# Cross-attention and routed experts on one core: the step from attention to experts rewritten

## The edit

The program is unrolled, without loops over groups. The parameters arrive transposed and repeated in one array, and w1 arrives expert by expert. Rows are scattered by rank to an area of token rows per expert, as soon as their group is placed. The areas' first 384 places per expert are set to zero at the start. After two groups each expert's first tile of 128 places is closed; eight early tiles, one per expert, read them as plain blocks. Later tokens begin behind that tile, and 11 late tiles are in the main path; eight more stand behind a condition. A row carries its token number for the scatter to the output. Router weights, centred and multiplied by the gain and by the output projection, are eight further columns of the output product (`woZ`), so that the logits come without the transposes of the normalised rows. Reciprocal roots are a power on GpSimd, sums of squares come from ScalarE, the mask is looked at on ScalarE, and ScalarE also copies `actT` and normalises the rows of a tile. The products with zeros remain only at the start.

```diff
-    TILES = (TOKENS + E * (P - 1)) // P
-    MAIN = (TOKENS + E * P // 2 + P - 1) // P
+    EARLY = 2
+    ZW = D + E
+    CAP = P + (TOKENS + P - 1) // P * P
+    PLACES = E * CAP
+    LATE_MAX = (TOKENS - P + E * (P - 1)) // P
+    LATE = E + 3
...
-            sp.wait_ge(rows_ready, 1)
-            sp.dma_start(token_rows.rearrange("(b q) n -> q b n", b=B), rows[:, :, :]).then_inc(rows_out, 16)
+            def load_tile(t, first):
+                if t >= SLOTS:
+                    sp.wait_ge(out_ready, t - SLOTS + 1)
+                sp.dma_start(slots[:, t % SLOTS, :], first).then_inc(slot_in[t % SLOTS], 16)
+
+            sp.wait_ge(early_placed, 16 * GB * EARLY)
+            for e in range(E):
+                load_tile(e, token_rows[e * CAP:e * CAP + P, :])
+
+            sp.wait_ge(late_placed, 16 * GB * (NG - EARLY))
+            sp.wait_ge(first_row_ready, 1)
...
             def keep_low(e):
+                pool.wait_ge(high_kept, e + 1)
+                for half in range(2):
+                    of = slice(e * F2 + half * FF, e * F2 + (half + 1) * FF)
+                    pool.tensor_tensor(w1_low[:, of], w1_raw[:, e % 2, half * FF:(half + 1) * FF],
+                                       w1_high.bitcast(F32)[:, of], ALU.subtract).then_inc(low_kept, 1)
...
+            def root_h(h):
+                pool.wait_ge(h_counted, h + 1)
+                step.done(pool.tensor_scalar(h_var[:, :], mv[:, :, 1], LN_EPS, None, ALU.add))
+                step.then()
+                pool.tensor_tensor(rows[:, own(h), RSTD], h_var[:, :], minus_half[:, :], ALU.pow).then_inc(h_rooted, 1)
...
+            def place_rows(h):
+                pool.wait_ge(place_ready, h + 1)
+                if h == 0:
+                    pool.wait_ge(blanked, 16)
+                for b in range(h * GB, (h + 1) * GB):
+                    pool.indirect_dma_start(out=token_rows[0:PLACES, :], in_=rows[:, b, :], in_offset=None,
+                                            out_offset=bass.IndirectOffsetOnAxis(ap=place_i[:, b:b + 1], axis=0),
+                                            bounds_check=last_place, oob_is_err=False,
+                                            ).then_inc(early_placed if h < EARLY else late_placed, 16)
...
+            keep_low(6)
+            keep_low(7)
+            place_rows(2)
+            root_r(3)
+            scatter(0)
+            scatter(1)
+            root_h(3)
+            scatter(2)
+            scatter(3)
+            place_rows(3)
+            for t in range(4, TILES):
+                scatter(t)
...
+            take_x1(2)
+            take_u(3)
+            choose(2)
+            take_m(3)
+            name_rows(0)
+            keep_low(0)
+            place(2)
+            product(0)
+            keep_low(1)
+            take_o(3)
+            product(1)
+            keep_low(2)
+            take_x1(3)
+            finish(0)
+            name_rows(1)
+            product(2)
+            keep_low(3)
+            finish(1)
+            choose(3)
+            name_rows(2)
+            product(3)
+            keep_low(4)
+            finish(2)
+            place(3)
+            late_table()
...
             def o_of(h):
                 pe.wait_ge(c_kept, h + 1)
-                for j in range(GB):
-                    last = pe.matmul(bank_u[0:S, j * D:(j + 1) * D], ctxT[:, j * S:(j + 1) * S], woT,
-                                     start=True, stop=True)
-                last.then_inc(o_done, 1)
+                for half in range(2):
+                    for j in range(2):
+                        n = 2 * half + j
+                        last = pe.matmul(bank_o[half][0:S, j * ZW:(j + 1) * ZW], ctxT[:, n * S:(n + 1) * S], woZ[:, :],
+                                         start=True, stop=True)
+                    last.then_inc(o_done, 1)
...
-            stay_busy(bank_g[1], 36)
-            hT_of(NG - 1)
-            logits_of(NG - 1)
-            map_of(NG - 2, ps_last_map, stop=False)
-            ranks_of(NG - 1)
-            stay_busy(bank_g[1], 14)
-            map_of(NG - 1, ps_last_map, start=False)
+            u_of(3)
+            m_of(3)
+            c_of(3)
+            h2T_of(0)
+            ranks_of(2)
+            up(0, 0, 0)
+            h2T_of(1)
+            up(0, 1, 0)
+            o_of(3)
+            for t in range(1, 5):
+                tile(t, E, early)
+            ranks_of(3)
+            for t in range(5, E):
+                tile(t, E, early)
+            pe.wait_ge(table_ready, 1)
```

More of the change, by code:

```diff
@@ L230, in build @@
[L230 to L240, removed]
@@ new lines, in build @@
+        ps_rows = bank_m[0:S, 3 * E:5 * E]
+        ps_part = [bank_o[0][0:S, g * GB * 2 * E:(g + 1) * GB * 2 * E] for g in range(NG)]
+        ps_rank, ps_count = bank_x[0:S, 0:GB * E], bank_x[:, GB * E:GB * E + E]
+        ps_h2T, ps_y = bank_m[:, 0:P], bank_c[:, 0:D]
+        bank_actT = bank_u
+        par_in, rest_in = sem("par_in"), sem("rest_in")
+        x_in = [sem(f"x_in{g}") for g in range(NG)]
+        ctx_in = [sem(f"ctx_in{s}") for s in range(RING)]
+        mask_in = [sem("mask_in0"), sem("mask_in1")]
@@ L292, in build @@
+        early_placed, late_placed = sem("early_placed"), sem("late_placed")
+        first_row_ready, table_ready = sem("first_row_ready"), sem("table_ready")
+        slot_in = [sem(f"slot_in{n}") for n in range(SLOTS)]
         h2_ready, h2T_done = sem("h2_ready"), sem("h2T_done")
@@ new lines, in _ @@
+            load_ctx(0)
+            sp.dma_start(rest_sb[:, :], ctx_rest[:, :]).then_inc(rest_in, 16)
+            for b in range(1, RING):
+                load_ctx(b)
+            load_mask(0)
+            load_ctx(5)
+            load_expert(0)
+            load_ctx(6)
+            load_expert(1)
+            load_ctx(7)
+            load_expert(2)
+            load_ctx(8)
+            load_mask(1)
+            load_ctx(9)
+            load_expert(3)
+            load_ctx(10)
+            load_expert(4)
@@ new lines, in _, with load_late @@
+            for e in range(E):
+                load_tile(e, token_rows[e * CAP:e * CAP + P, :])
+            sp.wait_ge(late_placed, 16 * GB * (NG - EARLY))
+            sp.wait_ge(first_row_ready, 1)
+            def load_late(start, stop):
+                for n in range(start, stop):
+                    first = sp.value_load(first_row_i[0:1, n:n + 1], min_val=0, max_val=PLACES + LATE_MAX * P - P)
+                    load_tile(E + n, token_rows[bass.ds(first, P), :])
+            load_late(0, LATE)
@@ L553, in right_half @@
-            def right_half(h):
-                act_.wait_ge(h_nb_ready, h + 1)
-                for j in range(GB // 2, GB):
-                    last = act_.activation(h_sb[:, j, :], rows[:, bass.ds(h * GB + j, 1), 0:D].rearrange("q o d -> q (o d)"),
-                                           ACT.Identity, bias=h_nb[:, j:j + 1],
-                                           scale=rows[:, bass.ds(h * GB + j, 1), RSTD])
-                last.then_inc(h_right_ready, 1)
-            keep_gram(0, 0)
@@ L607, in _, with squares @@
-            act_.wait_ge(th_ready, 1)
-            act_.activation(e1[:, :, :], th[:, :, :], ACT.Identity, bias=one[:, 0:1], scale=-1.0).then_inc(e1_ready, 1)
-            act_.activation(unused_silu[:, :], th[:, 0, 0:1], ACT.Silu)
-            def keep_h2T(t, slot):
+            def squares(h):
+                act_.wait_ge(res_ready, 2 * h + 1)
+                if h > 0:
+                    act_.wait_ge(r_rooted, h)
+                for j in range(GB):
+                    if j == 2:
+                        act_.wait_ge(res_ready, 2 * h + 2)
+                    last = act_.activation(square[:, j, :], res[:, j, :], ACT.Square, accum_out=sq_sum[:, j:j + 1])
+                last.then_inc(squared, 1)
@@ new lines, in _ @@
+            normalise_x(0)
+            widen()
+            normalise_x(1)
+            keep_xT(0)
+            keep_gram(0, 0)
+            column_sums(0, 0)
+            keep_q(0)
+            normalise_x(2)
+            keep_xT(1)
+            keep_q(1)
+            normalise_x(3)
+            keep_gram(0, 1)
+            column_sums(0, 1)
+            keep_xT(2)
+            outer(0)
+            keep_q(2)
+            round_high(0)
+            keep_gram(1, 0)
+            column_sums(1, 0)
@@ new lines, in _ @@
+            keep_xT(3)
+            keep_c(0)
+            keep_q(3)
+            round_high(1)
+            squares(0)
+            keep_gram(1, 1)
+            column_sums(1, 1)
+            see_mask(0)
+            outer(1)
+            round_high(2)
+            exponents(0)
+            keep_gram(2, 0)
+            column_sums(2, 0)
+            keep_c(1)
+            round_high(3)
+            squares(1)
+            see_mask(1)
+            keep_gram(2, 1)
+            column_sums(2, 1)
@@ new lines, in _ @@
+            outer(2)
+            round_high(4)
+            exponents(1)
+            keep_gram(3, 0)
+            column_sums(3, 0)
```

(283 more changed lines are left out.)

1321 lines of the change are left out of this document (548 added, 773 removed).

## What the kernel has to compute

```python
def xattn(q, k, v, mask):          # q = layernorm(x), k = v = context, 16 heads of 8
    Q, K, V = heads(q @ wq.T + bq), heads(k @ wk.T + bk), heads(v @ wv.T + bv)
    attn = where(mask, -inf, Q @ K.T / 2.828125)
    r = q + (attn @ V) @ wo.T + bo
    return ln_g * layernorm(r) + ln_b
def experts(h):                    # h = layernorm(x1)
    route = softmax(h @ router_w + router_b)
    e = argmax(route)
    a, g = split(h @ w1[e])        # w1: 8 x 128 x 1024
    return (silu(a) * g) @ w2[e] * max(route)   # w2: 8 x 512 x 128
x1 = x + xattn(layernorm(x), context, context, mask)
out = x1 + experts(layernorm(x1))
```

## Baseline

| | |
|---|---|
| time, median of 3 (lowest, highest) | 202.56 us (201.38, 203.99) |
| time of the profiled execution | 201.44 us |
| its span in the trace | 199.7 us |
| TensorE products busy | 158.7 us (79%) |
| TensorE weight loads busy | 129.9 us (65%) |
| VectorE busy | 123.4 us (62%) |
| ScalarE busy | 53.7 us (27%) |
| GpSimd busy | 79.2 us (40%) |
| mean granted TensorE clock | 0.888 of full speed |
| moved by DMA | 24.64 MB, 123 GB/s over the span |

### Profiler output for the unedited kernel

One profiled execution on the slowest core, in us unless ns is written; L12 is line 12 of the kernel. 1 busy time (PEld: TensorE's weight loads), 2 busy tenths in 40 slices (PEclk: granted clock), 3 DMA queues, 4 the chain that ended last, 5 costly groups with the idle time before them and its releaser, 6 DMA issues. The chain is left out here.

```text
span 199.7 us, 3385 instructions
## 1 busy us (share of the span) xinstructions
PE 158.7 (79%) x1046; PEld 129.9 (65%) x1046; DVE 123.4 (62%) x457; ACT 53.7 (27%) x122; POOL 79.2 (40%) x78
## 2 busy tenths in 40 slices
PE   7952999999999869982799207863999999999930
PEld 2742988989898859871664005321678888888820
DVE  1007516577679982999579998921277667766710
ACT  0200163422662251630432126100322332233100
POOL 7000027216317512446066800008727676533340
PEclk9995899999999978998569855797599999999996
DMA  6899981999995794600000000241101111100010
GB/s 183 264 249 284 258 341 29 295 403 359 309 357 174 237 286 135 243 0 0 3 0 0 2 0 0 69 99 43 34 16 38 34 40 29 34 15 14 28 32 1
DMA packets 11801, 24.64 MB, mean 123 GB/s; under 512 B 2000, under 2 KB 6848, under 8 KB 11782
## 3 DMA queue, kind: packets, MB, share of 16 engines
q1 hardware_dynamic: 8958, 22.18, 35.1%
q0 software_dynamic: 1088, 1.66, 3.3%
q10 hardware_dynamic: 1736, 0.56, 1.5%
HBM read 23.04 MB, written 1.95 MB: 125 GB/s over the span
## 5 line engine op out<-in xcount | busy, mean ns | idle before, releaser
L1017 PE MATMUL bank_g<-ctx_sb 128*128 128x129 f32 x352 | 49.6, 289 | 6.3 <-DMA rest_sb<-ctx_rest 6.3
L1017 PEld LDWEIGHTS bank_g<-ctx_sb 128*128 128x128 f32 x352 | 45.1, 201 | 9.0 <-DMA rest_sb<-ctx_rest 7.2
L460 POOL DMA_INDIRECT ctx_sb<-token_rows,token x17 | 17.4, 1022 | 24.5 <-DMA token_rows<-rows 19.6
L434 POOL TENSOR_TENSOR w_low<-w_sb,w_high (+1 forms) x4 | 18.1, 4536 | 20.5 <-ACT w_high L574 20.5
L466 POOL DMA_INDIRECT out<-ctx_sb,token x17 | 17.0, 1000 | 19.7 <-DVE ctx_sb L971 19.7
L963 DVE TENSOR_TENSOR ctx_sb<-ctx_sb,bank_g 128x512 f32<-128x512 f32 x17 | 11.7, 688 | 16.3 <-ACT ctx_sb L624 12.7
L624 ACT ACTIVATE ctx_sb<-bank_g 128x512 f32<-128x512 f32 x17 | 10.2, 600 | 35.4 <-PE bank_g L1186 35.4
L1202 PE MATMUL bank_u<-w_sb,actT 128*128 x136 | 18.1, 276 | 0.6 <-DVE ctx_sb L971 0.6
L1005 PE MATMUL bank_g<-idle 128*128 128x512 bf16 x66 | 17.0, 418 | 1.6 <-issue 1.6
L1183 PE MATMUL bank_g<-w_high,h2T_high 128*128 x34 | 17.4, 511 | 0.6 <-ACT h2T_high L617 0.6
L1202 PEld LDWEIGHTS bank_u<-w_sb,actT 128*128 128x128 f32 x136 | 16.5, 192 | 0.9 <-issue 0.8
(11 more groups left out here) (168 smaller groups left out, 284.0 us busy)
## 6 DMA issues: line engine op xcount, KB each, us to landing
ctx_sb<-ctx_rows SPq DMA_DIRECT2D x16, 709.5 KB
w_sb<-L_ffn_w SPq DMA_DIRECT2D x4, 1024.0 KB, 7.4
mask_sb<-mask SPq DMA_DIRECT2D x4, 541.5 KB
w_sb<-w SPq DMA_DIRECT2D x4, 512.0 KB, 8.1
token_rows<-rows SPq DMA_DIRECT2D x1, 818.8 KB
rows<-x SPq DMA_DIRECT2D x1, 768.0 KB
rest_sb<-ctx_rest SPq DMA_DIRECT2D x16, 18.1 KB
ctx_sb<-token_rows,token POOLq DMA_INDIRECT x17, 2.6
```

Source lines behind the costliest of these rows:

```text
L434: pool.tensor_tensor(w1_low[:, own], w1_sb[:, own], w1_high.bitcast(F32)[:, own], ALU.subtract).then_inc(low_kept, 1)
L460: pool.indirect_dma_start(out=slots[:, t * ROW:(t + 1) * ROW], out_offset=None, in_=token_rows[:, :], in_offset=bass.IndirectOffsetOnAxis( ...
L1017: last = pe.matmul(to, ctx_sb[:, j, c, 0:D], ctx_sb[:, j, c, :], start=(c == 0), stop=False)
```

## On the chip

New time over old: 1.164, so slower.

The changed kernel takes 234.57 us (233.69 to 235.33, four launches); beside it the kernel before took 201.97 us. The ratio is 1.164, 95% interval 1.154 to 1.174: slower. The profiled execution took 233.9 us, its span is 232.2 us. Medians and ranges in this document are over all launches of a kernel, and the ratios leave out launches that ran in a slower state at a lower clock.

What follows compares the result with a forecast made beforehand. Bound where the change acts: a 50 us gap between stages, filled by the last group's chain, GpSimd holding VectorE. 88 + 6 + 53.8 + 13.3 gives 161, plus 10 waits is 171, plus about 3: 174 us, range 164 to 192.

Steps and rivals of the forecast that it cites:

- the predicted span of 171 us: Whole kernel: stage, first-tile wait, tiles and tail give 161 us, plus 10 us estimated for waits: 171 us.
- The change keeps that work, so I leave this stage at 88 us.: Context stage, to its last product: limited by TensorE and loads before, work kept, so still 88 us.
- The forecast's strongest case to the other side: All 27 tiles run, 22.6 us more; ScalarE work and fixed order delay context stage 8 us: 205 us; slower, chance 0.05.
- Six microseconds from the stage's end to the first tile: Between context stage and first tile: an estimated 6 us for the last group's products.
- Nineteen tiles at 2.83 us: Tile stage: 19 tiles for 17, at the earlier kernel's period of 2.83 us, taking 53.8 us.
- Ten microseconds for waits between early and late tiles: Between early and late tiles: 10 us estimated, as VectorE serves tiles and last-group rows in one order; table before ninth.
- The tail, 13.3 us: After the last up-product to the end: 199.7 - 186.4 = 13.3 us, from the kernel before.
- Three microseconds for the time over the span: Measured time over profiled span: about 3 us, from 202.56 against 199.7 in the kernel before.
- The late tiles within eleven: Late tiles fit the 11 of the main path; otherwise all 27 tiles run, 8 x 2.83 = 22.6 us more.
- Subtractions cut in halves of an expert, counted as a relief for VectorE: Gap between stages: GpSimd's 4.49 us subtraction holds a VectorE add for 5.42 us; the change halves subtractions; no separate gain.

Runs made afterwards that it cites:

- the loads apart: Changed kernel with mask loads of groups 1 to 3 issued by ScalarE and w1 loads of experts 2 to 7 by GpSimd, outside SyncE's order: 223.28 us, ratio 1.077.

## Looking back

### Why the prediction was wrong

The forecast was a gain of 14% (174 us, range 164 to 192), and the kernel became 16% slower (234.57 us). The main cause is the stage that the forecast left alone. The last product of a context with itself ends at 115.6 us and not at 88.0: 27.6 of the 32.5 us by which the span grew. SyncE issues the context loads in one order with mask and expert loads, and stood 32.6 us for ScalarE to look at the mask and 35.4 us for GpSimd to free a raw w1 buffer. Neither engine was busy then: ScalarE stood 9.80 us for a context product and GpSimd 8.81 us for ScalarE before one such buffer was free, so that a late context load made the next one late. With these two kinds of loads issued by ScalarE and GpSimd themselves, and nothing else changed (26.83 MB moved in both), the stage ended at 93.7 us and the kernel took 223.28 us.

It is the largest step of the error and not the whole of it. Mending it gave back 11.3 us of the 32.6 that the kernel had become slower, because another wait then held the first tile. Two other orders cost as much: that of the steps of a tile on VectorE (11.4 us, mended alone) and that of scatters on GpSimd (12.2 us, mended on top of both).

Point by point, against the predicted span of 171 us (232.2 measured, 61.2 more). The first five terms add up to this: 27.6 + 2.7 + 12.4 + 18.0 + 0.4 = 61.1.

- **"The change keeps that work, so I leave this stage at 88 us." This step failed, 27.6 us.** The work is the same and the bytes nearly (26.83 MB for 24.64), but what decides when a load starts is new: two small rings whose waits stand in the same queue as the context loads. The forecast's strongest case to the other side named this stage, at 8 us, and put it down to ScalarE's added work and the fixed order. The place and the fixed order were right; the queue was not seen, and the size was a third.
- **Six microseconds from the stage's end to the first tile: 8.7.** Nearly right, and by luck: the stage ended so late that the root for the third group's rows, at 103.5 us, was long done. With the mask and w1 loads issued by ScalarE and GpSimd the stretch became 19.9 us, since this root stood on GpSimd behind four scatters (98.0 us, with its squares summed at 89.8). With this group's roots put before those scatters it was 14.1 us, and the time fell another 5.8 us, to 217.44.
- **Nineteen tiles at 2.83 us. Failed for the period, 12.4 us on the eleven late tiles.** They came every 3.95 us. The forecast took over the period of the kernel before and gave no reason why it should hold in the new order; with the full clock granted, TensorE is busy for only 3.1 us of such a period. The kernel before finishes tile t-2 in the turn of tile t; the changed one finishes t-1, whose product with w2 TensorE reaches only at the end of the turn. With the finish one turn later, and nothing else, the period was 2.83 us again and the time 223.15 us.
- **Ten microseconds for waits between early and late tiles. Mis-sized.** From the first tile to the ninth passed 50.7 us, where eight periods and the ten give 32.6: 18 us more. VectorE served both in one order, as the forecast said, but a good half was held on GpSimd, where the last group's scatters stood behind the output of the fourth tile, from 152.2 to 164.2 us. With the last group's root and scatters first on GpSimd, on top of the loads apart and the later finish, the stretch fell from 49.3 to 39.9 us and the time from 210.95 to 198.73 us. What holds the 7.3 us that are left above 32.6 wasn't tried.
- **The tail, 13.3 us: 13.7.** Right.
- **Three microseconds for the time over the span: 1.7 in the same execution (233.9 against 232.2).** The forecast set a median of three launches against the span of another execution; that execution took 201.44 us, 1.7 over its 199.7.
- **The late tiles within eleven.** Right: 19 tiles ran, 38 products of each kind with w1.
- **Subtractions cut in halves of an expert, counted as a relief for VectorE. They still hold it.** They come in pairs or fours: a logit product of 0.18 us took 4.91 us under four of them in the kernel with the loads apart. The Trainium skill, in SBUF — State Buffer, section "SBUF: two separate sides", says that a VectorE operation with two inputs in SBUF and a GpSimd operation that reads it take one port pair as an exclusive lock for a whole instruction, and do not share. The trace of that kernel agrees that one of them stands still, with 4.91 us; but the product stood for four instructions on end, not for one.

So the idea of the change is not refuted. Behind the context stage the kernel after needs 116.6 us where the kernel before needed 111.7 (199.7 - 88.0). With the three orders mended (loads, finish, and scatters of the last group) it needs 101.0 (195.7 - 94.7). The whole is then faster than the kernel before, 198.73 against 207.23 us side by side and against 201.97 in the earlier session: 2 to 4%, and not the 14% of the forecast. The stage still ends 6.7 us later than before in that kernel. No experiment tells whether the 1.6 MB of zeros written at the start, ScalarE's added work or the rest of the order costs this; it stays open. Which of the two rings, mask or w1, held more of the 27.6 us wasn't tried alone; each stood before one of the last two context loads.

### What to carry to other kernels

When loads of several kinds share an issuing queue, cost each wait in that queue by the engine that must release it: a small ring that is freed late stops all loads behind it, even if the engine that frees it is idle and only stands in its own order, and the profile shows it as holes in the traffic. Let the engine that frees a buffer issue its next load, if it has the time. When a software pipeline is rewritten, count for each engine's turn how late its inputs come in the other engine's turn, and put the steps of the longest chain (here the last group's root and scatters) before those that only drain results.

### What the runs showed of the hardware

- In the kernel with the loads apart, a logit product of 100x32 on VectorE was held for 4.91 us through four back-to-back subtractions on GpSimd (4.94 us together). In the changed kernel under a like set of four (5.39 us) an add of 128x512 took 1.54 us where it takes 0.69, and the next small operation 1.22 where it takes 0.15. The hold is sometimes one instruction and sometimes the whole set.
- A power of 100x4 on GpSimd takes 1.04 us, whereas a reciprocal root on VectorE and ScalarE in the kernel before was five or six operations of 0.16 to 0.20 us; the GpSimd way costs little by itself and much when it stands behind scatters of 1.0 us and 0.3 us between them.
- A scatter of 100 rows takes 1.0 us on GpSimd and about 2.5 us to land; the plain load of a tile's 128 rows lands in 1.9 us (66 KB).
- In the changed kernel's stretch of 88 to 116 us, where TensorE stands and starts again, the mean granted clock is 0.70 of full speed, and in the early tiles 0.76, against 0.94 in the late tiles. Of the two levels, 1.2 and 2.4 GHz, the lower one is granted at 145.5 to 148 us (0.50), after TensorE has stood for 5.25 us, and a product with w1 takes 0.78 us there; at 136 to 139 us the clock is full and it takes 0.48 us.
